# One-hot matrix and mask from ScalarE, the softmax denominator as a column of the node state, and the running minimum handed on with a per-step column

### What does this kernel compute?

```python
xl = x @ Wl; xr = x @ Wr; ee = eattr @ We
xj = xl[src]
h = leaky_relu(xj + xr[dst] + ee, 0.2)
logits = h @ att
m = segment_max(logits, dst, n)
ex = exp(logits - m[dst])
denom = segment_sum(ex, dst, n)
alpha = ex / denom[dst]
out = segment_sum(xj * alpha[:, None], dst, n) + b
```

### What was edited?

VectorE no longer builds ST. ScalarE makes both from the row of destinations: mpos = |2^100 x (dst - node)|, which is 0 on a node's edges and at least 2^100 elsewhere, and later in the same step ST = relu(1 - mpos). The gathered rows get a column of ones (width 258 in place of 257), the state H becomes HD with that width, and column 257 of it gathers the denominator in the product and in VectorE's update; ScalarE's DEN update and the sum taken with the exponential go. old_min of the next step is made from new_min and a precomputed column, 0 within a block and 1e29 where the block changes, ahead of the exponential. WeB moves into the last slot of xj, and GpSimd's gathers wait for its readers.

```diff
-BIG = 1.0e30
+OFF = 2.0 ** 100
+    WT = D + 2
-        H = sb("H", [P, NB, D])
+        HD = sb("HD", [P, NB, WT])
+        H = HD[:, :, 0:D]
-        WeB = sb("WeB", [P, 2, W])
-        xj = sb("xj", [P, XJ, G, W])
+        xj = sb("xj", [P, XJ, G, WT])
+        WeB = xj[:, XJ - 1, :, 0:W]
...
 GpSimd:
+                pool.wait_ge(s_we, 16 + 32 * (l + 1))
                 for k in range(STEPS):
...
 ScalarE, ahead of the first layer:
+                    a.activation(XL[0:PB, :, W:WT], ones[0:PB, 0:NB].unsqueeze(2), ACT.Copy).then_inc(s_one, 1)
...
 ScalarE, in the loop, after L710:
+                    if live(k, 0, STEPS):
+                        s = j % 4
+                        act.wait_ge(s_row[s], (base + k - s) // 4 * 32 + 32 if isinstance(k, int) else (base // 4 + 1) * 32 + (k - s) * 8)
+                        if reused(k, 0, 4) or l:
+                            act.wait_ge(s_min, base + k - 3)
+                        act.sem_inc(s_tick)
+                        a.activation(mpos[0:PB, s, :], dst_b[0:PB, s, :], ACT.Abs, bias=node_off[0:PB, bass.ds(blocks[j], 1)], scale=OFF).then_inc(s_mpos, 1)
                     if live(k, 3, STEPS):
...
-                        if reused(k, 3, 1):
-                            act.wait_ge(s_den, base + k - 3)
+                        if reused(k, 3, 1) or l:
+                            act.wait_ge(s_nm, base + k - 3)
                         act.sem_inc(s_tick)
-                        a.activation(ETs[0:PB, s, :], mk[0:PB, s, :], ACT.Exp, bias=new_min[0:PB, q:q + 1], scale=-1.0,
-                                     accum_out=den_t[0:PB, q:q + 1]).then_inc(s_num, 1)
+                        if live(k, 2, STEPS):
+                            a.activation(old_min[0:PB, (j - 2) % 4:(j - 2) % 4 + 1], new_min[0:PB, q:q + 1], ACT.Identity,
+                                         bias=new_block[0:PB, bass.ds(k - 2, 1)], scale=1.0).then_inc(s_old, 1)
+                        a.activation(ETs[0:PB, s, :], mk[0:PB, s, :], ACT.Exp, bias=new_min[0:PB, q:q + 1], scale=-1.0).then_inc(s_num, 1)
                         a.activation(resc[0:PB, q:q + 1], old_min[0:PB, q:q + 1], ACT.Exp, bias=new_min[0:PB, q:q + 1],
                                      scale=-1.0).then_inc(s_et, 1)
                         a.activation(NM[0:PB, bass.ds(b_, 1)], new_min[0:PB, q:q + 1], ACT.Copy).then_inc(s_nm, 1)
-                        act.wait_ge(s_et, base + k - 2)
+                    if live(k, 0, STEPS):
+                        s = j % 4
+                        act.wait_ge(s_mpos, base + k + 1)
                         act.sem_inc(s_tick)
-                        a.activation(DEN[0:PB, bass.ds(b_, 1)], DEN[0:PB, bass.ds(b_, 1)], ACT.Identity, bias=den_t[0:PB, q:q + 1],
-                                     scale=resc[0:PB, q:q + 1]).then_inc(s_den, 1)
-                    if live(k, 3, STEPS) and live(k, 2, STEPS):
-                        b_ = blocks[j - 2] if j >= 2 else held[LAG + j - 2]
-                        act.wait_ge(s_nm, base + k - 2)
-                        act.sem_inc(s_tick)
-                        a.activation(old_min[0:PB, (j - 2) % 4:(j - 2) % 4 + 1], NM[0:PB, bass.ds(b_, 1)], ACT.Copy).then_inc(s_old, 1)
+                        a.activation(ST[0:PB, s, :], mpos[0:PB, s, :], ACT.Relu, bias=ones[0:PB, 0:1], scale=-1.0).then_inc(s_st, 1)
                     if l == 0 and live(k, 1, STEPS):
...
-                    if live(k, 0, STEPS):
-                        s = j % 4
-                        act.wait_ge(s_st, base + k + 1)
-                        if reused(k, 0, 4) or l:
-                            act.wait_ge(s_min, base + k - 3)
-                        a.activation(mpos[0:PB, s, :], ST[0:PB, s, :], ACT.Copy, bias=BIG, scale=-BIG).then_inc(s_mpos, 1)
...
 TensorE:
-                            mm = t.matmul(ps[0:PB, 6, 0:D], Es[:, s, u, :], xj[:, r, u, 0:D], start=u == 0, stop=u == G - 1)
+                            mm = t.matmul(ps[0:PB, 6, 0:WT], Es[:, s, u, :], xj[:, r, u, :], start=u == 0, stop=u == G - 1)
...
 VectorE, ahead of the loops:
+            link(v.tensor_tensor(new_block[0:PB, 1:STEPS], block_f[0:PB, 1:STEPS], block_f[0:PB, 0:STEPS - 1], ALU.subtract))
+            v.tensor_scalar(new_block[0:PB, 1:STEPS], new_block[0:PB, 1:STEPS], START, None, ALU.mult)
...
 VectorE, in the loop:
-                        v.scalar_tensor_tensor(H[0:PB, bass.ds(b_, 1), :].rearrange("p o d -> p (o d)"), H[0:PB, bass.ds(b_, 1), :].rearrange("p o d -> p (o d)"),
-                                               resc[0:PB, r:r + 1], ps[0:PB, 6, 0:D], ALU.mult, ALU.add).then_inc(s_acc, 1)
+                        v.scalar_tensor_tensor(HD[0:PB, bass.ds(b_, 1), :].rearrange("p o d -> p (o d)"), HD[0:PB, bass.ds(b_, 1), :].rearrange("p o d -> p (o d)"),
+                                               resc[0:PB, r:r + 1], ps[0:PB, 6, 0:WT], ALU.mult, ALU.add).then_inc(s_acc, 1)
...
-                    if live(k, 0, STEPS):
-                        s = j % 4
-                        dve.wait_ge(s_row[s], (base + k - s) // 4 * 32 + 32 if isinstance(k, int) else (base // 4 + 1) * 32 + (k - s) * 8)
-                        if reused(k, 0, 4) or l:
-                            dve.wait_ge(s_mpos, base + k - 3)
-                        v.tensor_scalar(ST[0:PB, s, :], dst_b[0:PB, s, :], node_id[0:PB, bass.ds(block_at(0), 1)], None, ALU.is_equal).then_inc(s_st, 1)
...
-                dve.wait_ge(s_den, base + STEPS)
+                v.tensor_copy(DEN[0:PB, :], HD[0:PB, :, W])
```

More of the change, by code:

```diff
@@ L103, in program @@
     ea_rows = nc.dram_tensor("ea_rows", (2, ROWS * P), F32, kind="Internal").ap()
-    xl_table = [nc.dram_tensor(f"xl_table{l}", (N, W), F32, kind="Internal").ap() for l in range(2)]
-    tok_buf = nc.dram_tensor("tok_buf", (NX * CAP + N, W), F32, kind="Internal").ap()
+    xl_table = [nc.dram_tensor(f"xl_table{l}", (N, WT), F32, kind="Internal").ap() for l in range(2)]
+    tok_buf = nc.dram_tensor("tok_buf", (NX * CAP + N, WT), F32, kind="Internal").ap()
     me_rows = nc.dram_tensor("me_rows", (2, N), F32, kind="Internal").ap()
@@ L114, in sem @@
             return ctx.enter_context(nc.semaphore(name))
-        H = sb("H", [P, NB, D])
+        HD = sb("HD", [P, NB, WT])
+        H = HD[:, :, 0:D]
         XR = sb("XR", [P, NB, W])
-        XL = sb("XL", [P, NB, W])
+        XL = sb("XL", [P, NB, WT])
         Hn, XRn, XLn = H[0:PB], XR[0:PB, :, 0:D], XL[0:PB, :, 0:D]
@@ L126, in program @@
         ones = sb("ones", [P, P])
-        iota_i = sb("iota_i", [P, P], I32)
         iota_ci = sb("iota_ci", [P, 1], I32)
@@ L132, in program @@
         eps_col = sb("eps_col", [P, 1])
+        node_off = sb("node_off", [P, NB])
+        new_block = sb("new_block", [P, STEPS])
         SG = -(-STEPS // P)
@@ L169, in program @@
         resc = sb("resc", [P, 4])
-        den_t = sb("den_t", [P, 4])
         NM = sb("NM", [P, NB])
@@ L212, in program @@
         dst_s = carve(XLf, SC + 1, I32)
+        iota_i = carve(XLf, P, I32)
         descents = carve(XLf, SC)
@@ L231, in program @@
         w2_sb = carve(XRf, 2 * FC * D).rearrange("p (s f d) -> p s f d", s=2, f=FC)
-        tok = carve(XRf, len(MT) * W).rearrange("p (m d) -> p m d", m=len(MT))
+        tok = carve(XRf, len(MT) * WT).rearrange("p (m d) -> p m d", m=len(MT))
         y_sb = carve(XRf, len(MT) * D).rearrange("p (m d) -> p m d", m=len(MT))
@@ L252, in program @@
         tok_id = [carve(xjf, len(MT), I32) for _ in range(2)]
-        step_src = xjf[:, 4 * G * W:4 * G * W + SG * G * P].rearrange("p (c u e) -> p c u e", c=SG, u=G)
+        step_src = xjf[:, 4 * G * WT:4 * G * WT + SG * G * P].rearrange("p (c u e) -> p c u e", c=SG, u=G)
         zf = zs[:, :, :, :].rearrange("p s g w -> p (s g w)")
@@ L270, in program @@
         b2B = Wlr[:, :, :].rearrange("p c w -> p (c w)")
-        zero_rows = mpos[:, 0:2, :].rearrange("p s e -> p (s e)")[:, 0:W]
+        zero_rows = mpos[:, 0:2, :].rearrange("p s e -> p (s e)")[:, 0:WT]
         XR_zero = Srow[0:1, :, :, :].rearrange("p s g e -> p (s g e)")[:, 0:W].unsqueeze(1).to_broadcast([1, NB, W])
@@ L325, in program @@
         s_table = sem("s_table")
+        s_one = sem("s_one")
         s_state = sem("s_state")
@@ L334, in program @@
         s_sT, s_sT_out = sem("s_sT"), sem("s_sT_out")
-        s_den = sem("s_den")
         s_old = sem("s_old")
@@ L468, in _ @@
                     sp.dma_start(src_rows[KF * P:, :], src_f[0:LASTK, KF, :]).then_inc(s_src_out, 16)
+                sp.wait_ge(s_one, 1)
                 xl_v = xl_table[l].rearrange("(b p) w -> p b w", p=PB)
@@ L512, in _ @@
             cleared = 0
-            for buf, width, R in ((tok_buf, W, NX * CAP), (y_tok, D, N)):
+            for buf, width, R in ((tok_buf, WT, NX * CAP), (y_tok, D, N)):
                 RP = R // P * P
@@ L601, in staged_copy @@
             def staged_copy(feats, k, j):
-                g.tensor_copy(staged[0:PB, j:j + 1, :], feats[0:PB, bass.ds(k, 1), 0:D]).then_inc(s_staged, 1)
```

(22 more changed lines are left out.)

### What does the profiler show before the change?

How to read it: one execution, slowest core, us unless ns; L and a number is a source line. 1 busy time by engine, 2 the same in 40 slices (tenths; PEclk the granted TensorE clock), 3 DMA queues, 4 the chain that set the end, 5 groups by cost and what they waited for, 6 DMA issues and landing times.

```text
span 3816.3 us, 93462 instructions
## 1 busy us (share of the span) xinstructions
PE 3277.7 (86%) x16822; PEld 2535.6 (66%) x16823; DVE 2947.4 (77%) x9953; ACT 2614.8 (69%) x9033; POOL 1938.9 (51%) x1958
## 2 busy tenths in 40 slices
PE   3899999999999998796999999999999724599994
PEld 2688888888888886574666666666666424366662
DVE  4489999999999998785999999999999888211112
ACT  1399999999999997535999999999998513111210
POOL 1176666666666663035767677677775024311110
PEclk9999999999999999898999999999999955699997
DMA  5255555555555553007666666666665272221215
GB/s 134 71 140 133 134 133 133 132 134 134 134 134 133 133 133 78 11 0 167 151 144 148 145 145 149 145 146 147 146 146 121 54 166 79 57 89 53 81 55 145
DMA packets 306982, 449.91 MB, mean 118 GB/s; under 512 B 53204, under 2 KB 244869, under 8 KB 306922
## 3 DMA queue, kind: packets, MB, share of 16 engines
q0 software_dynamic: 94336, 246.64, 25.5%
q1 hardware_dynamic: 212586, 202.64, 22.5%
HBM read 399.01 MB, written 49.76 MB: 118 GB/s over the span
## 4 chain that ended last, share of the span: by engine, by line
PE 18%; ACT 12%; issue 11%; DVE 6%; ACTq 2%; DVEq 1%; SPq 1%; DMA 1%; POOL 1%; POOLq 0%
PE ps L1009 6%; PE ps L999 6%; ACT ETs L722 4%; PE ps L879 3%; ACT Es L710 2%; PE ps L913 2%; ACT resc L724 1%; ACT old_min L735 1%; ACT mpos L746 1%; ACT zs L704 1%; ACTq L698 1%; DVE zs L1280 1%; PE ps L889 1%; POOL tok_buf L644 1%; DVE H L1464 1%
## 5 line engine op out<-in xcount | busy, mean ns | idle before, releaser
L630 POOL DMA_INDIRECT xj<-xl_table,src_step x1760 | 1717.5, 976 | 808.0 <-PE ps L879 439.2
L879 PE MATMUL ps<-xj,Es 128*125 128x256 f32 x3520 | 944.2, 390 | 83.7 <-ACT Es L710 77.9
L913 PE MATMUL ps<-XR,ST 128*128 x3520 | 928.5, 387 | 80.3 <-issue 45.9
L1280 DVE CUSTOM_DVE_ANT_0 zs<-zs,att_relu 128x256 f32<-128x256 f32 x1760 | 846.1, 481 | 4.5 <-ACT zs L704 2.0
L879 PEld LDWEIGHTS ps<-xj,Es 128*125 128x125 f32 x3520 | 596.9, 187 | 284.0 <-ACT Es L710 112.8
L913 PEld LDWEIGHTS ps<-XR,ST 128*128 128x128 f32 x3520 | 603.3, 191 | 152.8 <-issue 105.5
L1303 DVE TENSOR_TENSOR zs<-xj,ps 128x514 f32<-128x514 f32 x880 | 603.1, 685 | 15.2 <-DMA xj<-xl_table,src_step 7.5
L704 ACT ACTIVATE zs<-zs 128x512 f32<-128x512 f32 x880 | 545.4, 620 | 90.7 <-issue 77.6
L1255 DVE SCALAR_TENSOR_TENSOR H<-H,resc,ps 125x256 f32 x880 | 421.1, 479 | 115.6 <-issue 67.7
L722 ACT ACTIVATE ETs<-mk,new_min 125x256 f32<-125x256 f32 x880 | 447.1, 508 | 41.6 <-DVE new_min L1271 33.9
L1271 DVE CUSTOM_DVE_ANT_0 mk<-mpos,ps,old_min 125x256 f32<-125x256 f32 x880 | 420.5, 478 | 48.3 <-ACT mpos L746 11.6
(11 more groups left out here) (241 smaller groups left out, 4351.5 us busy)
## 6 DMA issues: line engine op xcount, KB each, us to landing
dst_b<-dst_rows SPq DMA_DIRECT2D x880, 128.0 KB
xj<-xl_table,src_step POOLq DMA_INDIRECT x1760
XR<-in_L_ffn_w SPq DMA_DIRECT2D x16, 1024.0 KB, 7.7
ST<-ea_rows SPq DMA_DIRECT2D x880, 2.0 KB
xl_table<-XL SPq DMA_DIRECT2D x10, 1124.4 KB
tok_buf<-mpos SPq DMA_DIRECT2D x1, 7838.5 KB
XR<-tok_buf SPq DMA_DIRECT2D x8, 899.5 KB
y_tok<-mpos SPq DMA_DIRECT2D x1, 6144.0 KB
```

The costliest lines, as they stand in the source:

```text
L630: g.indirect_dma_start(xj[:, s, u, :], None, xl_table[l], bass.IndirectOffsetOnAxis(src_step[:, u, k:k + 1], 0)).then_inc(s_xj[s], 16)
L879: mm = t.matmul(ps[0:PB, 6, 0:D], Es[:, s, u, :], xj[:, r, u, 0:D], start=u == 0, stop=u == G - 1)
L913: mm = t.matmul(ps[:, 2 * s + u, 0:W], ST[:, r, u * P:(u + 1) * P], XR[:, bass.ds(blocks[j], 1), :].rearrange("p o w -> p (o w)"), start=T ...
L1280: return v.tensor_tensor_reduce(zs[:, s, u, 0:D], zs[:, s, u, 0:D], att_relu[:, :], 1.0, zs[:, s, u, D:W], ALU.mult, ALU.add, nlog[:, r, u ...
```

### What were the times without the change?

| | before |
|---|---|
| time, median of 3 | 3819.88 us |
| the profiled execution | 3818.44 us, span 3816.3 us |
| TensorE busy | 3277.7 us (86%) |
| VectorE busy | 2947.4 us (77%) |
| ScalarE busy | 2614.8 us (69%) |
| GpSimd busy | 1938.9 us (51%) |
| mean granted TensorE clock | 0.949 |

### Faster or slower?

Run time went down by 1.7%.

| | before | after |
|---|---|---|
| time, median | 3819.95 us (4 runs) | 3752.88 us (4 runs, 3751.19 to 3756.97) |
| ratio | | 0.9829, 95% interval 0.9817 to 0.9841 |
| span of the profiled execution | 3816.3 us | 3752.2 us |
| loop of layer 0, first to last update of H | 1302.1 us | 1279.9 us |
| loop of layer 1, first to last update of H | 1186.6 us | 1150.3 us |

A forecast was written before the change was run, and what follows sets the result against it. TensorE was taken to bound layer 0 and ScalarE, after the change, layer 1. From 3820 us, 31 gained in layer 1 and 4 lost to the wider aggregation gave 3793 us, range 3745 to 3840.

The forecast's parts named there:

- ScalarE's load stays about as it is: Edge loops, each step: ScalarE gains 0.67 us and loses 0.66, with one instruction fewer and no wait for the denominator.
- The turn's idle time stays: Layer 1: ScalarE idle for 8.75% of the stretch, about half at the loop's turn, and that half stays.
- TensorE stays the limit of layer 0, so nothing is gained there: Layer 0 edge loop: TensorE, busy for 96.75% of a stretch, stays the limit; no gain from the change.
- VectorE's relief counts in layer 1 alone: The ST comparison, 0.369 us a step, leaves VectorE; this counts in layer 1, where VectorE leads with 95.75%.
- Layer 1 gains 31 us: Layer 1 edge loop: ScalarE then sets the step; 0.07 us a step gained over 440 steps, 31 us.
- The aggregation's two further columns cost 4 us: Layer 0: aggregation grows from 256 to 258 columns, under 1% of about 1 us, 4 us for 440 steps.
- The way to the other side, TensorE waiting for a late ST: TensorE's XR product waits for ST, above all at the turn: 3912 us, a third of it 3850; slower 0.22.

### Why was the prediction wrong?

The time fell from 3819.95 to 3752.88 us, by 67 us; the forecast was 27: 31 us gained in layer 1, 4 lost in layer 0. Measured were 22.2 us gained in the loop of layer 0 and 36.3 in that of layer 1. The main cause is that the comparison which builds ST left VectorE: with a pass of its size given back to VectorE in every step the kernel took 3808.92 us, and 53.5 of the 58.5 us that the two loops had gained were gone. It pays only because ScalarE was relieved as well: with ST and the mask moved to ScalarE and its old work kept, the kernel took 4092.90 us.

In layer 0 this acts at the turn of the loop, every eight steps, where ScalarE, VectorE and TensorE load their block numbers. TensorE waits there on two paths of nearly the same length, ScalarE's to Es (the transposed exponentials) and VectorE's to nlog (the negated logits), and the change shortened both. Where one of them was kept or made long, a good part of the gain of layer 0 was gone: 5.0 us were left of 22.2 with ST still on VectorE, 8.3 with a pass of that size given back to VectorE once a turn, and 12.6 with ScalarE held back once a turn. In layer 1 it acts at the turn and in the other steps too.

- **ScalarE's load stays about as it is: nearly right.** The forecast was 0.67 us gained against 0.66 lost a step; by its own terms the two are the other way round (0.387 + 0.09 + 0.186 = 0.66, and 0.49 + 0.09 + 0.09 = 0.67), and the 0.09 gained is idle time, not load. From 2000 to 2400 us ScalarE was busy for 363.54/148 = 2.456 us of a step before and for 382.97/152.5 = 2.511 after, 0.055 more. The mask pass went from 400 to 497 ns with its bias column, old_min from 187 to 290. The Trainium skill, "ScalarE: Activation LUTs", in the section "What ACT_TABLE_LOAD costs", says that each pointer operand adds about 93 ns to an ACTIVATE. The 97 and 103 ns measured here are near that.
- **The turn's idle time stays: this step failed.** I took ScalarE's idle time at the turn as fixed. It fell from 0.84 to 0.30 us in layer 1 and from 0.67 to 0.09 in layer 0 (11.3 us for 135 steps, 1.5 for 137). Before, ScalarE's load of block numbers began when its last pass was over; after, it begins under that pass. What held it back was a wait of ScalarE for its own result near the end of a step. With the update of the denominator and its wait taken out, but the copy of the minimum from NM and its wait kept, the idle time in layer 0 was 0.76 us; with that copy gone too and ST still on VectorE, it was 0.40. With one wait for its last ST pass added to the changed kernel ahead of each turn, and nothing else, the kernel took 3784.87 us in place of 3752.88, 9.6 us more in the loop of layer 0 and 21.8 in that of layer 1. That wait made the idle time 1.05 and 1.36 us, longer than before the change, so the 32 us are an upper bound for what the earlier load is worth; its worth by itself was not measured.
- **TensorE stays the limit of layer 0, so nothing is gained there: this step failed.** TensorE was busy for 96.75% of a stretch there, and within the steps it did stay the limit (2.79 us a step before, 2.78 after), but the rest were waits at the turn: in 400 us, 8.2 for ScalarE's Es and 5.5 for which the profile shows no releaser and which stayed (5.6 after). The turn of eight steps got shorter from 23.77 to 23.37 us; 0.36 of the 0.40 us lie in the stretch of TensorE's work around the waits for Es and nlog, and the loop got 22.2 us shorter. With ST left on VectorE and ScalarE relieved, it got only 5.0 us shorter (1302.1 to 1297.1), because TensorE then waited 9.4 us in 400 for VectorE's nlog; with the whole change it waited 4.8.
- **VectorE's relief counts in layer 1 alone: this step failed.** A pass of ST's size given back to VectorE only in the first step after each turn took the kernel from 3752.88 to 3781.56 us, and 13.9 us of that lie in layer 0. Given back in all steps it took 3808.92 us, a ratio of 0.9989 to the kernel before (0.9980 to 0.9999).
- **Layer 1 gains 31 us: near the 36.3 measured, but by luck.** The 31 us were to come from ScalarE's idle time apart from the turn. That idle time did fall, from 0.14 to 0.07 us a step, but ScalarE's load rose by 0.055, which leaves some 0.01 us a step, about 5 us. What made up the sum was the turn, put at nothing: there ScalarE's idle time fell by 0.54 us, 29 us in 54 turns. Of the 37.8 us that the pass given back to VectorE in all steps costs in layer 1, 14.4 come from the step after the turn and the rest from the other seven.
- **The aggregation's two further columns cost 4 us: not seen.** One of its matmuls took 382 ns before and 381 after in layer 0.
- **The way to the other side, TensorE waiting for a late ST:** the wait exists in layer 1, 12.8 us in 400, but the wait for Es there, 15.6 us before, is gone; in layer 0 TensorE doesn't wait for ST.

What stays open: 5.6 us of the gain lie outside the loops, 4.0 of them between the two loops; no run looked into them. How the gain of layer 1 divides between the turn and the other steps is not settled: it is known through the pass that was given back, with ScalarE as full as in the whole change, and through ScalarE's idle times.

### What carries over to other kernels?

An engine that is busy for 97% of a stretch can still give back time: look at what ends its last waits, and at every turn of a loop count all paths that start with an engine's own loads, since the second one takes over when the first is shortened (relieving ScalarE alone brought 5 us in layer 0, relieving both 22). Moving a pass to a full engine pays only with the work that makes room for it: the move alone took 4092.90 us, with the room made 3752.88. Look for waits of an engine for its own results just ahead of a loop's turn: here one of them kept the engine's next load from starting under the passes still to run (idle 0.76 us a turn with it, 0.40 without).

### What did the runs show of the hardware?

ScalarE's stream can run ahead of its passes: in the kernel after the change the load of the block numbers began at 906.4 us, while the ST pass that started at 906.23 ran and another of 0.36 us was still to come, and the load of 0.55 us was hidden; before the change it began at 922.1, after the pass from 921.64 to 922.04. The Trainium skill, "Perfetto Trace Analysis", in the section on the DVE / Act Engine Instruction, says that the sequencer is ready for the next instruction once it has pushed one into the wait queue; these times agree. I had not expected that one wait ahead of each turn could cost 32 us (3784.87 against 3752.88 us), nor that a single VectorE pass of 0.35 us in one step of eight could cost 0.26 us a turn in layer 0 (13.9/54) on an engine that was idle for 16.4% of a stretch there.
